# Gates by halves, one gated block for the last 32 rows of four experts, and first products a step further ahead

### Which function is being tuned?

```python
probs = softmax(x @ router_w + router_b)            # 8 experts
topk_probs, topk_idx = top_k(probs, 2)              # gates: zero but for the two largest
for e in range(8):                                  # x: (1024, 192), h: (1024, 288)
    h = gelu(x @ w1[e] + b1[e])
    out += (h @ w2[e] + b2[e]) * gates[:, e:e + 1]
```

### What does the change do?

Three things are changed in the experts' loop.

- The gates are computed for each half of the tokens apart: logits of tiles 0 to 3 right before the loop and gates at u = 1, logits of tiles 4 to 7 at u = 3 and gates at u = 5. The first exponential is ScalarE's, before its first GELU; the second is `e ** x` on GpSimd. The router's dummy products go.
- The last 32 rows of four experts become one block that is treated like a ninth expert with gates of its own for each row: `hl` (first products), `g` (a product with the 0/1 matrix `sel` that spreads four gates over 128 rows), multiplied on VectorE *ahead* of the second products, then split into parts and multiplied once (`z`, 3 matmuls a tile, K = 128). With the odd blocks the gated biases are added into the same bank, so `b2` goes. The blocks come at u = 4, 7, 10 and 13 (`LEFT`), their `z` two passes later. A unit's own second products are then 24 matmuls for 36.
- TensorE makes the first products of unit u + 1 (`ahead`) before the second ones of unit u - 1. The high and low parts have 6 slots for it.

With this the late weights get an area of their own in `R`, are loaded earlier and split one piece a pass; the recurrence on VectorE now waits for the last piece.

```diff
 def unit_chunks(u):
-    e = u % E
-    n = 2 * u + u // 4
-    chunks = []
-    if e % 4 == 0:
-        chunks.append((n, 2 * E + e // 4, 4 + u // 4 % 2))
...
-    return chunks + [(n + i, 2 * e + i, (2 * u + i) % 4) for i in range(2)]
+    return [(2 * u + i, 2 * (u % E) + i, (2 * u + i) % 6) for i in range(2)]
+
+def ahead(u):
+    return [c for v in ((0, 1) if u == 0 else (u + 1,)) if v < UNITS for c in unit_chunks(v)]
+
+LEFT = {4: 0, 7: 1, 10: 2, 13: 3}
@@ plan_fills @@
+    f.add(("router0", 0), bank=4)
...
-                f.add(("x", "moe", 2), bank=4, by="x_ready", at=7)
-                f.add(("x", "moe", 3), bank=5, by="x_ready", at=8)
-                f.add(("busy", "router0"), bank=6, by="order")
-                f.add("router0", bank=6)
+                f.add(("x", "moe", 2), bank=6, by="x_ready", at=7)
+                f.add(("x", "moe", 3), bank=7, by="x_ready", at=8)
+            if u in LEFT:
+                f.add(("hl", LEFT[u]), bank=5 + 2 * (u % 2), by="left_gelu")
+                f.add(("g", LEFT[u]), bank=4 + 2 * (u % 2))
...
+            if u - 2 in LEFT:
+                for pr in range(2):
+                    f.add(("z", LEFT[u - 2], pr), bank=4 + 2 * (u % 2) + pr)
+            if u in (2, 6):
+                f.add(("ct", u // 4), bank=unit_chunks(u)[0][0] % 4, by="ct_ready")
+            if u == 3:
+                f.add(("router0", 1), bank=unit_chunks(u)[0][0] % 4)
@@ SyncE @@
-            sp.wait_ge(wlo, NM)
-            sp.dma_start(T[:, 0:2 * LATE_N], late).then_inc(loaded["late"], 16)
-            sp.wait_ge(wlo, NM + 2 * len(late_cuts))
+            sp.wait_ge(psum_filled, f.done["ot", 0, 1, 3])
+            sp.dma_start(R[:, RAW:RAW + 2 * LATE_N], late).then_inc(loaded["late"], 16)
             sp.dma_start(raw_f, full).then_inc(loaded["full"], 16)
@@ GpSimd, ahead of the late pieces @@
+            pool.wait_ge(gmax_ready, 2)
+            nc.gpsimd.tensor_tensor(gat[:, 1, 4:8], euler[:], gat[:, 1, 4:8], ALU.pow).then_inc(pool_exp_ready, 1)
@@ ScalarE @@
+            gate_exp(1, 0)
             for u in range(UNITS):
+                if u in (3, 7):
+                    hf = u // 4
+                    name = ("ct", hf)
+                    filled(name)
+                    nc.scalar.activation(ctT[:, HALF * hf:HALF * (hf + 1)], bank(name)[0:E],
+                                         ACT.Copy).then_inc(ct_ready, 1)
...
                 if u > 1:
                     late_high()
-                    late_high()
@@ VectorE @@
+            gate_logits(("router0", 0), slice(0, 4))
             norm_tiles(H, tiles=range(4, 8))
-            x_low("moe", (2, 3))
...
                 if u == 1:
-                    gates(slice(0, NT), False)
...
+                    act_exp()
+                    expert_gates(0)
+                if u == 5:
+                    dve.wait_ge(pool_exp_ready, 1)
+                    expert_gates(1)
...
+                if u in LEFT:
+                    n = LEFT[u]
+                    filled(("g", n))
+                    dve.wait_ge(left_gelu, n + 1)
+                    V.tensor_tensor(glf[n % 2], glf[n % 2], bank(("g", n)), ALU.mult).then_inc(
+                        bank_free[f.bank["g", n]], 1)
...
+                if u == 1:
+                    x_low("moe", (2, 3))
+                if u == 3:
+                    gate_logits(("router0", 1), slice(4, NT))
@@ TensorE @@
+            router(("router0", 0), range(0, 4), early_a, early_b, EARLY["router"], R_RT)
...
-                    for n, c, _ in unit_chunks(u):
+                    for n, c, _ in ahead(u):
...
-                    busy("router0", 8)
-                    pe.wait_ge(x_ready, 8)
-                    router("router0", range(NT), early_a, early_b, EARLY["router"], R_RT)
+                if u in LEFT:
...
+                    pe.wait_ge(ct_ready, n // 2 + 1)
+                    pe.wait_ge(sel_ready, 1)
+                    mm(bank(name), sel[:, n % 2], ctT[:, HALF * (n // 2):HALF * (n // 2 + 1)], True,
+                       True).then_inc(psum_filled, 1)
...
+                    for pr in range(2):
+                        free(("y", v, pr))
```

More of the change, by code:

```diff
@@ L608, in _ @@
             pool.wait_ge(wlo, NM + NL + 1)
[L610 to L614, removed]
+            for _ in ("H", "Z"):
+                for t in (4, 6):
+                    one_over_std(n, t, 2)
+                    n += 1
             def weighted(b):
@@ L815, in _ @@
                     x_high("moe", (2, 3))
[L817 to L825, removed]
+                if u in LEFT:
+                    n = LEFT[u]
+                    filled(("hl", n))
+                    if n >= 2:
+                        act.wait_ge(left_low, n - 1)
+                    c = C_B1 + 2 * E + n % 2
+                    nc.scalar.activation(glf[n % 2], bank(("hl", n)), ACT.Gelu, bias=col[:, c:c + 1],
+                                         scale=1.0 / WS).then_inc(left_gelu, 1)
+                if u - 1 in LEFT:
+                    n = LEFT[u - 1]
+                    act.wait_ge(bank_free[f.bank["g", n]], f.release["g", n][1])
+                    if n >= 2:
+                        filled(("z", n - 2, 1))
+                    nc.scalar.activation(glh[n % 2], glf[n % 2], ACT.Copy).then_inc(left_high, 1)
                 if u > 1:
-                    late_high()
                     late_high()
@@ L1814, in _ @@
                 if u:
                     v = u - 1
[L1817 to L1820, removed]
+                    pe.wait_ge(hp_ready, 2 * v + 2)
                     if v == 0:
                         pe.wait_ge(wlo, NM)
-                    free(("y", v, 0))
@@ L1824, in _ @@
-                    free(("y", v, 1))
-                    for part in (terms[0:1], terms[1:3]):
+                    for pr in range(2):
+                        free(("y", v, pr))
+                        for j in range(2):
+                            o = bank(("y", v, pr))[:, C * j:C * j + C]
+                            x = slice(P * (2 * pr + j), P * (2 * pr + j) + P)
+                            for n, c, slot in unit_chunks(v):
+                                w = slice(C * c, C * c + C)
+                                mm(o, hgh[slot][:, x], m2[:, 0, w], j == 0 and n % 2 == 0, False)
+                                mm(o, hgl[slot][:, x], m2[:, 0, w], False, False)
+                                last = mm(o, hgh[slot][:, x], m2[:, 1, w], False, n % 2 == 1)
+                        last.then_inc(psum_filled, 1)
@@ L1830, in _ @@
[L1830 to L1843, removed]
-                            last.then_inc(psum_filled, 1)
+                                t = 2 * pr + j
+                                o = bank(name)[:, C * j:C * j + C]
@@ new lines, in _ @@
+                                x = slice(P * t, P * t + P)
+                                mm(o, glh[n % 2][:, x], m2[:, 0, w], j == 0, False)
+                                mm(o, gll[n % 2][:, x], m2[:, 0, w], False, False)
+                                last = mm(o, glh[n % 2][:, x], m2[:, 1, w], False, n % 2 == 0)
+                            for j in range(2 * (n % 2)):
+                                t = 4 * (n // 2) + 2 * pr + j
+                                last = mm(bank(name)[:, C * j:C * j + C], ctT[:, P * t:P * t + P], b2s[:], False, True)
@@ new lines, in _ @@
+                            last.then_inc(psum_filled, 1)
+                    if u in (2, 6):
+                        hf = u // 4
+                        pe.wait_ge(gate_ready, hf + 1)
+                        name = ("ct", hf)
+                        free(name)
+                        for i in range(4):
+                            last = T_.transpose(bank(name)[0:E, P * i:P * i + P], gat[:, 4, 4 * hf + i], ident)
+                        last.then_inc(psum_filled, 1)
+                    if u == 3:
+                        pe.wait_ge(x_ready, 8)
+                        router(("router0", 1), range(4, NT), early_a, early_b, EARLY["router"], R_RT)
@@ L1845, in _ @@
                     if u == UNITS - 1:
                         turn("mix1", (0, 1))
[L1847 to L1854, removed]
-                                last = mm(bank(name)[:, C * j:C * j + C], ctT[:, P * t:P * t + P], b2s[:], True, True)
-                            last.then_inc(psum_filled, 1)
```

111 lines of the change are left out of this document (73 added, 38 removed).

### What does the profiler show before the change?

The page is one execution under the profiler, slowest core; times in us unless marked ns, Lnnn a source line. Parts: engine busy times, 40 slices in busy tenths (PEclk is TensorE's granted clock), DMA queues, the critical chain, the costliest instruction groups (busy, mean ns, idle before and its releaser), DMA issues.

```text
span 438.7 us, 9103 instructions
## 1 busy us (share of the span) xinstructions
PE 388.3 (89%) x3705; PEld 268.1 (61%) x3705; DVE 355.4 (81%) x796; ACT 214.6 (49%) x364; POOL 101.0 (23%) x142
## 2 busy tenths in 40 slices
PE   3899999786989799999997999887999888798787
PEld 3899757685646477766773444344569435655755
DVE  3978698998867555687699999988999769876985
ACT  3585396376457686845421776001492032362251
POOL 2745209030411341522011157301101010000000
PEclk9999998898599999999999999989999999599997
DMA  7764000400060003000000000000000000000011
GB/s 262 303 208 190 1 1 3 164 1 3 0 247 2 1 1 109 1 0 1 2 0 1 0 1 2 0 0 1 0 1 2 0 0 3 2 0 1 3 37 37
DMA packets 4234, 17.52 MB, mean 40 GB/s; under 512 B 857, under 2 KB 1762, under 8 KB 3682
## 3 DMA queue, kind: packets, MB, share of 16 engines
q1 hardware_dynamic: 4194, 16.95, 10.6%
HBM read 16.16 MB, written 0.79 MB: 39 GB/s over the span
## 4 chain that ended last, share of the span: by engine, by line
DVE 49%; PE 31%; ACT 8%; issue 6%; POOL 2%; DMA 1%; SPq 0%; DVEq 0%; ACTq 0%; POOLq 0%
PE PS L1534 27%; DVE R L1104 7%; DVE R L1381 3%; DVE R L1379 3%; DVE Q L1094 2%; DVE Q L1139 2%; DVE R L990 2%; DVE R L1432 2%; POOL rstd L548 1%; PE PS L1683 1%; DVE R L1135 1%; DMA T<-tok_w 1%; ACT Q L892 1%; DVE Q L1120 1%; ACT Q L812 1%
## 5 line engine op out<-in xcount | busy, mean ns | idle before, releaser
L1534 PE MATMUL PS<-m,Q 128*128 128x192 f16 (+1 forms) x576 | 51.9, 245 | 3.4 <-ACT Q L824 2.4
L1534 PEld LDWEIGHTS PS<-m,Q 128*128 128x128 f16 (+1 forms) x576 | 45.8, 96 | 12.7 <-issue 7.0
L545 POOL TENSOR_SCALAR ve<-mv 128x2 f32<-128x2 f32 (+1 forms) x36 | 9.3, 258 | 144.6 <-DVE mv L1010 121.6
L1323 DVE TENSOR_TENSOR Q<-Q 128x512 f16<-128x512 f32 x36 | 25.6, 723 | 20.8 <-ACT Q L812 20.5
L1534 PE MATMUL PS<-early_a 128*128 128x512 f16 x167 | 41.3, 400 | 0.0
L1534 PE MATMUL PS<-X_hi,R 128*128 128x512 f16 x144 | 39.6, 379 | 1.2 <-DVE H L1181 1.2
L807 ACT ACTIVATE Q<-PS,col 128x512 f32<-128x512 f32 x36 | 24.8, 688 | 29.3 <-PE PS L1534 29.2
L1534 PE MATMUL PS<-Q,R 64*64 64x32 f16 (+11 forms) x1024 | 31.2, 194 | 6.6 <-DVE Q L1159 4.4
L1534 PE MATMUL PS<-R,K 128*128 128x512 f32 x66 | 33.4, 627 | 3.4 <-DVE R L1421 3.4
L1534 PEld LDWEIGHTS PS<-Q,R 64*64 64x64 f16 (+1 forms) x1024 | 30.1, 112 | 8.9 <-issue 5.7
L1104 DVE TENSOR_SCALAR R<-Q,K 128x1024 f16<-128x1024 f16 x80 | 32.5, 479 | 0.3
(11 more groups left out here) (230 smaller groups left out, 884.2 us busy)
## 6 DMA issues: line engine op xcount, KB each, us to landing
R<-tok_x SPq DMA_DIRECT2D x8, 480.0 KB, 4.0
T<-tok_w SPq DMA_DIRECT2D x6, 480.0 KB, 7.2
T<-late SPq DMA_DIRECT2D x1, 2632.0 KB, 8.7
T<-moe SPq DMA_DIRECT2D x1, 2304.0 KB, 8.3
T<-moe SPq DMA_DIRECT2D x1, 1728.0 KB, 7.7
T<-full SPq DMA_DIRECT2D x1, 1152.0 KB, 5.6
R<-early SPq DMA_DIRECT2D x1, 776.0 KB, 10.5
out<-H SPq DMA_DIRECT2D x4, 192.0 KB, 1.9
```

The costliest lines, as they stand in the source:

```text
L545: nc.gpsimd.tensor_scalar(ve[:, t:t + w], mv[:, t:t + w, 1], EPS, None, ALU.add).then_inc(pool_step, 1)
L1323: V.tensor_tensor(hgl[slot], ge[n % 3], hgh[slot], ALU.subtract).then_inc(hp_ready, 1)
L1534: return T_.matmul(o, w, x, start=start, stop=stop, skip_group_check=True)
```

### How long did it take before?

| | |
|---|---|
| median of 3 runs | 442.58 us (441.71 to 442.63) |
| the profiled execution | 440.5 us |
| its span, first to last instruction | 438.7 us |
| TensorE busy | 388.3 us |
| VectorE busy | 355.4 us |
| ScalarE busy | 214.6 us |
| GpSimd busy | 101.0 us |
| mean granted TensorE clock | 0.953 |
| the experts' loop, first h to last addition | 122 to 227 us |

### What happened to the run time?

New time over old: 0.9877, so faster.

The kernel after the change: median 437.19 us over 4 runs (434.38 to 439.71), beside 442.61 for the kernel before on the same chip, a ratio of 0.9877 (95% interval 0.9841 to 0.9914). A second set of ten runs of it gave 438.48 us (435.22 to 441.21), beside 442.35, a ratio of 0.9901 (0.9866 to 0.9935). It is faster, by 5.4 us in the first set and 3.9 in the second by the medians, where 8.5 were forecast. The profiled execution took 437.15 us, its span 435.4.

A forecast was written before the change was run, and what follows sets the result against it. TensorE's work bounds the experts' middle, handoff order its start and end. Terms -5.8, -3.0, -1.4 (-10.2) and +1.7 for the clock make -8.5: 440.5 profiled becomes 432.0, plus 2.1 gives 434.1 us; range 430 to 439.

The forecast's parts named there:

- rival 2: Whole change: more of the gain is given back, through handoffs, VectorE, clock or float32 products; 436.5 to 441.7 us, chance 0.22.
- VectorE's extra 7 us laid badly: Experts' loop: VectorE's about 7 us of added work falls where it is not hidden; no separate size given.
- a long low clock: TensorE: a cold time like the 13.4 us one before, costing 6.7 us for 1.7, total 439.1 us.
- signs of being wrong: Experts' stage: a power over 8 us, or TensorE waiting for low halves in the middle.
- Start: Experts' loop up to the end of y(3): 151.5 us for 157.29, -5.8 us, including a 2.9 us wait ahead of y(1).
- Middle: Experts' loop from y(3) to y(13): 54.6 us for 57.6, -3.0 us.
- Hidden only if it lies well: VectorE in the experts' loop: about 7 us of added work against 7.4 us free in 31.
- Power: GpSimd's second exponential, 128x32: 4.9 us, ending near 150.7, before VectorE asks at 154.1.
- Rival 4: GpSimd's exponential takes 19 us and holds up VectorE's second gates, then TensorE; 446 us, chance 0.05.
- Tail: From y(13)'s end to the next layer norm, set by VectorE: 10.9 us for 12.3, -1.4 us.
- Products: TensorE in the experts' loop: 144 fewer short second products at 86 ns each, -12.3 us.
- Clock: TensorE, behind the wait ahead of y(1): one short cold time, 3.3 us at half rate, +1.7 us.

### Why was the prediction partly right?

The direction, the bound and the range held. The single time did not: 434.1 was given, 437.2 and 438.5 were measured. That is inside rival 2 ("more is given back", 436.5 to 441.7), and by two items of its list, "VectorE's extra 7 us laid badly" and, in the second profile, a long low clock. One of the prediction's own signs of being wrong came too: TensorE waited for a low half in the middle of the stage, that of the gated block.

- **Start, right.** First GELU at 124.17 (124.1; the load ahead of it starts at 122.87, 0.02 us behind the exponential, so the drain that the prediction mentions does not show), y(1) after a wait of 2.87 (2.9) at 137.02 (136.9), low clock behind it, y(3) ends at 153.35: 151.5 forecast and 1.7 for the clock make 153.2. It was a price that the change need not pay: 4.4 to 5.7 us came back when the low part of X went first.
- **Middle, the step that failed.** 54.6 us forecast, 153.35 to 212.05 = 58.7 measured. Without z(0)'s wait the same code takes 54.25. So 4.4 us were lost there, 3.02 of wait and the rest of low clock. The failed sentence is the one on VectorE: "Hidden only if it lies well". The prediction then used undisturbed prices, 1.3 for low halves and 3.25 for gates, and checked only the power's end against VectorE's asking. What I did not lay out is what GpSimd does *behind* the power: four pieces without a pause and a fifth soon behind, 153.2 to 161.5. Beside them VectorE took 1.9 us more for the low halves and 1.6 more for the gates. The kernel before shows it already, in its timelines of GpSimd and VectorE: a pair of low halves beside two pieces takes 2.37 us, and the second piece 1.79.

```profile
141.25 1.28 POOL L553 TENSOR_TENSOR late_a<-T,late_a 128x576 f16<-128x576 f32 x1 [16.39 <-ACT T L712]
142.49 1.79 POOL L553 TENSOR_TENSOR late_b<-T,late_b 128x576 f16<-128x576 f32 x1
142.46 2.37 DVE L1323 TENSOR_TENSOR Q<-Q 128x512 f16<-128x512 f32 x2
```

- **Power, right in kind.** 5.81 us for 4.9. It ends at 153.2, VectorE asks at 157.9. Rival 4 falls, though the wait of z(0) that it priced came by another road.
- **Tail, right.** 212.05 to 222.99 = 10.9 us, as forecast.
- **Products, a middle that is right by luck.** 83 ns each and two changes of tile size a unit at 0.1 us, where I had 86 ns and none. By that the removal is worth 144 x 0.0825 + 32 x 0.1 = 15.1 us, not 12.3. A plain step came out at 4.14 for 4.3, 1.6 us less in ten. Against it, `g` took 1.05 us each for 0.86 (0.8 in all, 0.6 of it in the middle) and the second gate copy 1.28 us for my 0.5. That the middle without the wait is 54.25 for 54.6 is these errors cancelling.
- **Clock, too small.** One short low time was counted, +1.7 us. In the loop of the changed kernel two were seen, in both of its profiles. Behind the wait of z(0) the low time lasted about 3.4 us in one and about 10 in the other; the second one, again 3.4 us, was behind y(1) in the first and at 124.2 us, with no wait over 1.3 us ahead of it, in the other. At half rate these cost up to 3.4 and 6.8 us. From 124 to 221 us the version without the two waits has none, in both of its profiles. What decides whether the clock falls, and for how long, stays open.

From the next norm on the changed kernel took 0.9 us more than before (212.41 for 211.53). The other profiles that have the changed kernel's code from there on lie between 210.9 and 212.4, so one profile of each kernel can't tell this from spread.

### What carries over to other kernels?

Work that is made to wait on a helper engine does not only come late, it comes without a pause: when an operation that waits for another engine, or is slow, goes into a queue, lay out what stands behind it, and beside which work of the other engines that will run. Price an engine's added work beside its neighbour's, not alone; the trace of before often has a disturbed twin of the same operation. And where a change shortens the main engine's work, look at each small wait with the order of the engine that ends it: two reorderings of a few lines were worth more here (9.5 to 10.8 us) than the change as it stood (3.9 to 5.4).

### What did the runs show of the hardware?

- Fewer rows can cost more: a change between 32*128 and 128*128 tiles is 0.1 us, more than one 192-column product of 0.083. With three short ones between six full ones a short product costs 0.14 us, a full one in its place 0.08.
- A VectorE operation with two inputs in SBUF beside GpSimd's subtractions of 128x576 is stretched (pairs of low halves 3.16 to 3.45 us for 1.28), and so are most of these subtractions (1.73 to 1.84 for 1.28). Both lose. Operations of VectorE with one input don't (0.17 and 0.18 us). Beside GpSimd's power, which has two inputs in SBUF as well, a pair of low halves took 1.34 us.
- GpSimd's power on 128x32 takes 5.81 us in eight of the nine profiles that have it, 5.43 in the ninth. In the eight a low half of VectorE begins 0.16 us ahead of the power, in the ninth (no step ahead) the first comes 0.8 us behind its start.
- A float32 product over 8 rows by 512 columns takes 1.05 us, one over 128 rows 0.86. Two changes of tile size at 0.1 us would make the difference; that was not tried by itself.
